# Filler work spread over an attention phase, and one PSUM bank moved from the gate ring to a mask broadcast

## The edit

In a phase, the generator is no longer advanced after the fourth and the eighth step of each query block; whatever is left of it runs after the last step, where the drain loop already stood. In the expert stage the gate accumulators go from three PSUM banks to two (in step with the up accumulators), and the freed bank, `pbm`, receives the broadcast of `build_mrep`, which had shared bank 2 of `py` with the row that it is made from.

```diff
                 emit_PV(g, 1)
-                if nxt is not None:
+                if nxt is not None and (qb * NG + g) % 4 != 3:
                     next(nxt, None)
...
-    pg = esD.enter_context(nc.psum_tensor("pg", [128, 3, 512], F32))
+    pg = esD.enter_context(nc.psum_tensor("pg", [128, 2, 512], F32))
     pu = esD.enter_context(nc.psum_tensor("pu", [128, 2, 512], F32))
     py = esD.enter_context(nc.psum_tensor("py", [128, 3, 512], F32))
+    pbm = esD.enter_context(nc.psum_tensor("pbm", [128, 512], F32))
...
-                    gpar = (t * NMC + mc) % 3
-                    spar = mc % 2
+                    gpar = mc % 2
...
                         build_mrep(e_seq[pos + 1], lambda: py[0:1, 2, 0:512], "py2",
-                                   lambda: py[:, 2, 0:512], "py2")
+                                   lambda: pbm[:, :], "pbm")
```

More of the change, by code:

```diff
@@ L752, in build_nc @@
                             start=(kc == 0), stop=(kc == FC - 1)))
-                        ub.append(lambda e, kc=kc, mc=mc, t=t, par=par, spar=spar: e.matmul(
-                            out=pu[:, spar, 0:TAU],
+                        ub.append(lambda e, kc=kc, mc=mc, t=t, par=par, gpar=gpar: e.matmul(
+                            out=pu[:, gpar, 0:TAU],
                             lhsT=wu_sb[:, par, kc, mc * 128:(mc + 1) * 128],
@@ L759, in build_nc @@
                     sc.op("tensor", gb, reads=[f"wg{par}"] + xnr, writes=[f"pg{gpar}"])
[L760 to L763, removed]
+                    sc.op("tensor", ub, reads=[f"wu{par}"] + xnr, writes=[f"pu{gpar}"])
@@ L764, in build_nc @@
+                    sc.op("scalar", [lambda e, gpar=gpar: e.activation(
+                        out=sgscr[:, gpar, :], in_=pg[:, gpar, 0:TAU], func=AF.Silu)],
+                        reads=[f"pg{gpar}"], writes=[f"sgscr{gpar}"])
                     if e_idx < NE:
-                        sc.op("vector", [lambda e, spar=spar, e_idx=e_idx, t=t: e.tensor_tensor(
-                            out=umscr[:, spar, :], in0=pu[:, spar, 0:TAU],
+                        sc.op("vector", [lambda e, gpar=gpar, e_idx=e_idx, t=t: e.tensor_tensor(
+                            out=umscr[:, gpar, :], in0=pu[:, gpar, 0:TAU],
@@ L767, in build_nc @@
                             in1=m_rep[:, e_idx % 2, t * TAU:(t + 1) * TAU],
                             op=AluOpType.mult)],
[L769 to L774, removed]
+                            reads=[f"pu{gpar}", f"m_rep{e_idx % 2}"],
@@ L775, in build_nc @@
+                            writes=[f"umscr{gpar}"])
+                        sc.op("vector", [lambda e, gpar=gpar, tpar=tpar, mc=mc: e.tensor_tensor(
+                            out=tbuf[:, tpar, mc, :], in0=sgscr[:, gpar, :],
+                            in1=umscr[:, gpar, :], op=AluOpType.mult)],
+                            reads=[f"sgscr{gpar}", f"umscr{gpar}"],
                             writes=[f"tbuf{tpar}_{mc}"])
                     else:
[L777 to L780, removed]
+                        sc.op("vector", [lambda e, gpar=gpar, tpar=tpar, mc=mc: e.tensor_tensor(
+                            out=tbuf[:, tpar, mc, :], in0=sgscr[:, gpar, :],
+                            in1=pu[:, gpar, 0:TAU], op=AluOpType.mult)],
+                            reads=[f"sgscr{gpar}", f"pu{gpar}"],
```

## The computation

```python
x = x + attention(layernorm(x))            # 16 heads of 64, 2048 keys, softmax, output projection
x = x + ffn(layernorm(x))

def attention(X):
    q, k, v = split(X @ W_qkv + b_qkv)     # per head
    a = softmax(q @ k.T / sqrt(64))
    return (a @ v) @ W_out + b_out

def ffn(x):                                # 8 experts, width 2048, every expert computed for every token
    s = softmax(x @ Wr); w, i = top_k(s, 2); w = w / w.sum()
    y_e = (silu(x @ Wg[e]) * (x @ Wu[e])) @ Wd[e]
    return sum_over_top2(w * y_e) + (silu(x @ Sg) * (x @ Su)) @ Sd
```

## Where the time went without the edit

| what | value |
|---|---|
| time, median of 2 runs | 4317.16 us (4316.62 to 4317.70) |
| the profiled execution's own time | 4318.27 us |
| its span on the slowest core (the eight cores: 4298.1 to 4316.7) | 4316.7 us |
| PE / DVE / ACT busy over the span | 89% / 46% / 24% |
| 2000 to 3000 us (expert stage) | PE 979.41, DVE 513.89, ACT 111.09 us busy, granted clock 0.98 |
| 600 to 1000 us (attention) | PE 313.85, DVE 123.15, ACT 271.39 us busy, granted clock 0.93 |
| gate / up / down matmuls, mean of each | 383 / 381 / 379 ns, 4608 of each |
| idle before the gate / up / down matmuls, in all | 12.3 / 10.5 / 0.1 us |

### Its profile

The page is one execution under the profiler, slowest core; times in us unless marked ns, Lnnn a source line. Parts: engine busy times, 40 slices in busy tenths (PEclk is TensorE's granted clock), DMA queues, the critical chain, the costliest instruction groups (busy, mean ns, idle before and its releaser), DMA issues.

```text
span 4316.7 us, 49515 instructions; the slowest of 8 cores (4298.1 to 4316.7 us)
## 1 busy us (share of the span) xinstructions
PE 3852.5 (89%) x18176; PEld 1667.9 (39%) x18176; DVE 1983.9 (46%) x3185; ACT 1016.3 (24%) x1405; POOL 174.1 (4%) x207
## 2 busy tenths in 40 slices
PE   3678877777369999999999999999999999999999
PEld 0232323231124444444444444444444444444444
DVE  3424232323623445555554554554554554555555
ACT  2275757676101101101111111111111111111110
POOL 2100000000200000000000000000000000000000
PEclk7799899998579999999999999999999999999999
DMA  2200000000033211321122122211321132122212
GB/s 79 42 8 8 8 8 8 1 1 1 1 59 49 40 30 30 49 40 30 30 49 40 30 38 42 40 30 30 49 40 30 30 49 40 30 36 44 39 30 78
DMA packets 110590, 141.71 MB, mean 33 GB/s; under 512 B 2707, under 2 KB 84756, under 8 KB 110356
## 3 DMA queue, kind: packets, MB, share of 16 engines
q0 software_dynamic: 103392, 121.66, 17.8%
q1 hardware_dynamic: 6964, 16.89, 1.2%
HBM read 251.81 MB, written 8.39 MB: 60 GB/s over the span
## 4 chain that ended last, share of the span: by engine, by line
PE 70%; DVE 1%; DMA 1%; issue 0%; POOL 0%; DVEq 0%; POOLq 0%
PE pg L748 23%; PE pu L753 23%; PE py L718 23%; DMA wds<-sd 1%; DVE mrow L652 0%; DVE m_rep L657 0%; PE py L654 0%; PE py L645 0%; DVE x L726 0%; DVEq L109 0%; POOL wgs L221 0%; POOL wus L221 0%; POOLq L213 0%
## 5 line engine op out<-in xcount | busy, mean ns | idle before, releaser
L748 PE MATMUL pg<-xn,wgs 128*128 128x512 bf16 x4608 | 1102.7, 383 | 12.3 <-DMA wgs<-sg 12.3
L753 PE MATMUL pu<-xn,wus 128*128 128x512 bf16 x4608 | 1096.8, 381 | 10.5 <-DMA wds<-sd 10.5
L718 PE MATMUL py<-tbuf,wds 128*128 128x512 bf16 x4608 | 1018.1, 379 | 0.1
L761 ACT ACTIVATE sgscr<-pg 128x512 f32<-128x512 f32 x576 | 343.9, 597 | 2728.3 <-PE pg L748 2728.3
L765 DVE TENSOR_TENSOR umscr<-pu,m_rep 128x512 f32<-128x512 f32 x512 | 354.0, 691 | 1126.1 <-PE pu L753 1126.1
L726 DVE TENSOR_TENSOR x<-x,py 128x512 f32<-128x512 f32 x1152 | 766.9, 685 | 136.5 <-PE py L718 134.7
L748 PEld LDWEIGHTS pg<-xn,wgs 128*128 128x128 bf16 x4608 | 452.1, 98 | 566.8 <-issue 30.3
L753 PEld LDWEIGHTS pu<-xn,wus 128*128 128x128 bf16 x4608 | 452.1, 98 | 563.8 <-issue 25.3
L718 PEld LDWEIGHTS py<-tbuf,wds 128*128 128x128 bf16 x4608 | 449.6, 98 | 545.1 <-issue 28.2
L506 ACT ACTIVATE PTs<-pS 128x1024 bf16<-128x1024 f32 x512 | 491.9, 1020 | 241.2 <-PE pS L492 241.0
L771 DVE TENSOR_TENSOR tbuf<-sgscr,umscr 128x512 bf16<-128x512 f32 x512 | 354.6, 693 | 54.2 <-DVE umscr L765 1.4
(11 more groups left out here) (89 smaller groups left out, 1163.5 us busy)
## 6 DMA issues: line engine op xcount, KB each, us to landing
wgs<-wg POOLq DMA_DIRECT2D x32, 1024.0 KB, 8.3
wus<-wu POOLq DMA_DIRECT2D x32, 1024.0 KB, 12.2
wds<-wd POOLq DMA_DIRECT2D x32, 1024.0 KB, 8.0
y<-x SPq DMA_DIRECT2D x4, 2048.0 KB, 6.9
x<-x_in SPq DMA_DIRECT2D x1, 6144.0 KB, 23.5
wq<-wqkv POOLq DMA_DIRECT2D x8, 768.0 KB, 7.4
wgs<-sg POOLq DMA_DIRECT2D x4, 1024.0 KB, 9.5
wus<-su POOLq DMA_DIRECT2D x4, 1024.0 KB, 14.7
```

What stands on the lines that cost most here:

```text
L718: builders.append(lambda e, kd=kd, hc=hc, par=par, tpar=tpar, ppar=ppar: e.matmul(out=py[:, ppar, 0:TAU], lhsT=wd_sb[:, par, kd, hc * 128: ...
L748: gb.append(lambda e, kc=kc, mc=mc, t=t, par=par, gpar=gpar: e.matmul(out=pg[:, gpar, 0:TAU], lhsT=wg_sb[:, par, kc, mc * 128:(mc + 1) * 128],
L753: ub.append(lambda e, kc=kc, mc=mc, t=t, par=par, spar=spar: e.matmul(out=pu[:, spar, 0:TAU], lhsT=wu_sb[:, par, kc, mc * 128:(mc + 1) * 128],
L761: sc.op("scalar", [lambda e, gpar=gpar, spar=spar: e.activation(out=sgscr[:, spar, :], in_=pg[:, gpar, 0:TAU], func=AF.Silu)], reads=[f"pg ...
```

## Timing with the edit

Slower: a run takes 1.1% more time than it did.

The change makes the kernel slower by about 46 us. Its undisturbed executions took 4362.56 to 4364.48 us, those of the kernel before 4316.58 to 4319.15 us; the ratio is 1.0106, with a 95% interval of 1.0092 to 1.0120. The profiled execution took 4363.97 us, and its span is 4362.4 us (all cores: 4342.8 to 4362.4).

What follows compares the result with a forecast made beforehand. It took PE to bound the expert stage and the exponentials to pace attention's V and unfilled steps. Boundaries 29 us plus clock 10 less expert stage 17 gave +22 us, so 4339 us, range 4312 to 4362.

Steps and rivals of the forecast that it cites:

- The direction: Whole kernel: slower by 22 us; chance of slower by over 2% 0.03, within 2% 0.96.
- The boundaries: Between attention phases: next scores wait for centred K, 4.8 us at four, 3.4 us at three, together 29 us.
- The pacing: Attention's steps: gaps saved by spreading unfilled steps balance four of them falling on blocks' last steps, where filler was free; zero.
- The clock: Attention's boundaries and block ends: PE idles longer and starts again at the lower clock, 10 us added.
- The expert stage: Broadcast builds: row matmuls no longer wait for the broadcast's copy, 0.84 us three times in seven builds, about 17 us off.
- The smaller gate ring: Expert stage: two gate banks suffice, since ACT reads an accumulator long before its bank returns; nothing expected.
- The other side: Attention: spread filler smooths Q and K steps, 1 us per skip, clock free, boundaries half hidden; kernel ends at 4295 us.

## Looking back

### Why the prediction was wrong

The prediction was 4339 us, in a range of 4312 to 4362; measured were 4362.6 to 4364.5. The direction, the longer boundaries and the gain in the expert stage held. What failed is what the prediction put inside the phases: nothing for the moved pieces ("I put the balance at zero") and 10 us for TensorE's clock ("I add 10 us"). Together they measured 35 us. The pieces cost about 13 to 18 us and the clock about 17 to 22, as worked out below.

**The main cause of the slowdown.** (A phase is two heads, a block is eight steps of one query block, a piece is what one call of the generator issues; seven of the eight phases carry pieces.) The change costs 69 us in attention, 67 of them in two nearly equal parts, and returns 23 us in the expert stage. One part, 32 us, is the mean of K. It ran hidden in a phase; now it stands on VectorE behind the last norm of the phase, and the next phase's scores wait for it, 4.8 us at the first boundary. With that mean taken ahead of the V pieces and the rest of the skipping kept, the seven boundaries shrank from 146.9 to 113.0 us (114.7 before the change) and the kernel took 1.0070 times the time of the kernel before instead of 1.0157 for attention's part alone. The other part, 35 us, lies inside the phases, and it comes from the skip in a block's last step: with skips there only, the time inside was 35.0 us longer; with skips in the fourth step only, 4.3 us. In the last step ACT closes the softmax for 3.8 us, and filler ran beside that work. Without it PE idles there, its clock is at the lower level, 1.2 GHz, for 154 us inside the phases where it was 93, and pieces move to steps in which they cost time. With eight unread matmuls of 512 columns put into the last step, the time at the lower clock came down to 71 us and 22 of the 35 us came back, about 24 us in the whole time (ratio 1.0102 for 1.0157).

**The boundaries**, right. Forecast were 4.8 us at each of the four plain boundaries and 3.4 us at the three with an output projection, 29 us together. Measured: 4.9, 4.8, 5.3 and 4.7 us at the plain ones, 3.9, 4.5 and 4.1 at the others, 32.2 us. VectorE worked in strict program order there: the reduction starts 0.03 us after the norm's end. The Trainium skill, in "PSUM — Partial Sum Buffer", section "Engine vs sequencer instructions", says that VectorE's queue is strictly first in, first out; the trace agrees with that here, with those 0.03 us.

**The pacing, put at zero**, the first step that failed. The forecast was that the gaps saved by the skips make up for the pieces moved into paying steps. The gaps before the fourth to eighth pair of exponentials in a block went from 107.2 to 111.5 us: they fell in the first three blocks (45.8 to 36.7, 29.8 to 27.1, 29.8 to 23.8) and rose in the last, which had been unfilled (1.7 to 23.8). That is 4.3 us. To it come the block starts: in the last block the start now has a V piece at 0.85 us where there was no filler, and in the second block a Q or K piece at 1.31 us where there was a V piece at 0.85, which makes 7 x (0.85 + 0.46) = 9 us, an estimate from these gaps. Together they are 13 us, and 13 us is also what the unread matmuls did not bring back (681.4 against 668.1 us), with the clock at the lower level for less time than before the change.

**The clock, put at 10 us**, the second. The gaps at the starts of blocks grew by 30 us, from 42.1 to 72.1; 9 of them are the pieces just named, and the other 21 are what the unread matmuls brought back (71.9 to 50.8). That may be somewhat too much for the clock, since these matmuls left less time at the lower clock (71 us) than there had been before the change (93). Another measure is the spread over the cores: with attention's part alone, one core had 135 us at the lower clock and 697.8 us inside the phases, another 154 and 703.1, so 0.28 us for each us at the lower clock, and 61 us more of it make 17 us, an estimate. The split between clock and pieces stays open by that much. The prediction saw that PE idles at block ends but gave it a round figure, and missed that the change also moves two large Q or K pieces of each phase to the start of the second block, where the clock is often low: one of them took 3.07 us for 1.89, and the gap it made was 3.01 us where there had been 1.36 with a V piece. A trace of the kernel before has the price of such a start: 2.44 to 3.51 us in place of 1.31, at the first steps of four of the seven phases. The Trainium skill, in "TensorE: Matmul & The Clock Gate", section "HAM oscillation — how this bites in real kernels", describes a kernel whose matmul bursts each start cold because the waits between them let the clock fall, a penalty paid again in every turn of the loop. By that rule the loss recurs at each block. The trace agrees: between the last exponential of a block and the third pair of the next, the clock was at the lower level at some time in all 21 turns inside the seven phases, where it was in 17 of them before the change. The waits here, 1.18 and 1.57 us at the turn looked at, are shorter than those of the page's kernel.

**The expert stage, put at 17 us**, right in mechanism and too small. It gained 23 us on the slowest core, alone as well as in the whole change, and so hid 6 us of the miss. The row matmuls no longer wait for the copy of the broadcast, and the build of the broadcast row for expert 1 is 2.6 us shorter, which makes 18 us in seven. The rest was not in the sum; one part of it that shows is that the low clock behind that build ends earlier. The first gate matmuls take 3.59 us in both kernels and the following up matmuls 3.16 before and 2.72 after. The smaller gate ring cost nothing, as forecast (12.3 and 12.5 us of idle time before the gate matmuls).

**The other side, 4295 us**, did not come: smoothing of the Q and K steps exists (the first block's later gaps fell by 9 us over seven phases), but it was nowhere near the losses.

### What to carry to other kernels

A filler slot under another engine's serial work was worth more here than one in a steady step: leaving it empty cost 35.0 us, and leaving the fourth step empty 4.3 us. Before spreading a generator's pieces, ask where its last piece goes; a dependent piece at the end turns from hidden into exposed even if it is only 3.4 us of VectorE work. When idle time of PE moves, price the clock from the profile's own slow starts, and look at which piece runs first behind the idle time. When pieces move, add up their gaps slot by slot before calling the balance zero.

### What the runs showed that was not expected

Behind waits of 1.2 and 1.6 us on PE, with short matmuls between them, the granted clock went from 1.00 to 0.66 in the next 5 us. But that is not fixed by PE's work just ahead: the kernel before and the one with unread matmuls have nearly the same instructions and waits at the same turn, the one from the first to the second block of the third phase (waits of 1.06 and 0.55 us, and of 1.07 and 0.55), yet here are the windows of the kernel before:

```profile
426.00:431.00 5.00, 3.94 (x19) 1.44 (x17) 2.54 (x4) 4.01 (x7) 0.00 (x0) 1.00 0.00 0
431.00:436.00 5.00, 4.45 (x23) 1.86 (x23) 1.49 (x4) 3.64 (x5) 0.00 (x0) 0.66 0.00 0
```

The clock fell to 0.66 in the one and stayed at 1.00 in the other. Why it did stays open. At this turn the clock thus fell before the change as well, and what the change added there is the longer piece at the lower clock. Only the sums over all blocks are safe to compare: 93 us at the lower clock inside the phases and 42.1 us of gaps at block starts before the change, 154 and 72.1 after it, and 71 and 50.8 with the unread matmuls beside attention's part.
